# Dependent steps with waits of their own, and all four engines' instruction lists in a new order

**Profiler page.** One profiled execution on the slowest core, in us unless ns is written; L12 is line 12 of the kernel. 1 busy time (PEld: TensorE's weight loads), 2 busy tenths in 40 slices (PEclk: granted clock), 3 DMA queues, 4 the chain that ended last, 5 costly groups with the idle time before them and its releaser, 6 DMA issues.

```text
span 469.2 us, 10398 instructions
## 1 busy us (share of the span) xinstructions
PE 439.5 (94%) x3624; PEld 299.3 (64%) x3624; DVE 396.6 (85%) x1064; ACT 343.0 (73%) x655; POOL 344.1 (73%) x409
## 2 busy tenths in 40 slices
PE   4997999999899999978999998999999999999996
PEld 4754668788466666545646765576658665766664
DVE  2999899686898888899899989999989867478665
ACT  1698886755989787865798478967995776668552
POOL 2754478999665798689868996799979774477552
PEclk9998999999999999999999999999999999999999
DMA  7300101000310000000000000000000000000000
GB/s 231 116 2 28 41 0 36 2 2 6 116 54 2 2 1 1 1 2 1 1 2 1 0 2 2 1 1 1 1 18 9 1 1 22 2 1 2 24 2 22
DMA packets 7635, 8.98 MB, mean 19 GB/s; under 512 B 800, under 2 KB 5408, under 8 KB 7584
## 3 DMA queue, kind: packets, MB, share of 16 engines
q1 hardware_dynamic: 5328, 7.24, 5.0%
q10 hardware_dynamic: 2256, 1.08, 0.8%
HBM read 7.27 MB, written 1.05 MB: 18 GB/s over the span
## 4 chain that ended last, share of the span: by engine, by line
PE 68%; DVE 11%; issue 7%; ACT 6%; POOL 3%; DMA 2%; SPq 1%; DVEq 0%; POOLq 0%; ACTq 0%
PE bank L1678 11%; PE bank L1679 11%; PE bank L1682 11%; PE bank L1705 6%; PE bank L1707 6%; PE bank L1706 6%; PE bank L1835 3%; DVE x L2139 2%; DMA moe_raw<-in_moe 2%; PE bank L1221 2%; DVE b_hid L2113 2%; PE bank L1712 1%; PE bank L1253 1%; PE bank L1755 1%; ACT b_silu L1893 1%
## 5 line engine op out<-in xcount | busy, mean ns | idle before, releaser
L2411 POOL TENSOR_TENSOR b_hid_lo<-b_hid,b_hid_hi 128x512 f16<-128x512 f32 x143 | 171.3, 1210 | 47.4 <-ACT b_hid_hi L1900 45.4
L1893 ACT ACTIVATE b_silu<-bank 128x512 f32<-128x512 f32 x144 | 85.8, 597 | 47.4 <-PE bank L1682 46.8
L2113 DVE SCALAR_TENSOR_TENSOR b_hid<-bank,b_silu 128x512 f32<-128x512 f32 x144 | 97.4, 685 | 27.2 <-ACT b_silu L1893 18.2
L1678 PE MATMUL bank<-x_hi,wsplit 128*128 128x512 f16 x284 | 107.7, 379 | 3.2 <-DVE b_hid L2113 2.9
L1682 PE MATMUL bank<-x_lo,wsplit 128*128 128x512 f16 x284 | 107.6, 379 | 0.0
L1679 PE MATMUL bank<-x_hi,wsplit 128*128 128x512 f16 x284 | 107.6, 379 | 0.0
L1705 PE MATMUL bank<-wsplit,b_hid_hi 128*128 128x128 f16 x576 | 100.1, 219 | 4.7 <-DVE x L2139 4.5
L1900 ACT CAST b_hid_hi<-b_hid 128x512 f16<-128x512 f32 x144 | 88.1, 612 | 19.3 <-DVE b_hid L2113 18.3
L1707 PE MATMUL bank<-wsplit,b_hid_lo 128*128 128x128 f16 x576 | 100.1, 219 | 0.0
L1706 PE MATMUL bank<-wsplit,b_hid_hi 128*128 128x128 f16 x576 | 100.1, 219 | 0.0
L2139 DVE SCALAR_TENSOR_TENSOR x<-bank,b_w_branch,x 128x128 f32<-128x128 f32 x256 | 71.5, 340 | 8.0 <-PE bank L1707 7.7
(11 more groups left out here) (278 smaller groups left out, 880.7 us busy)
## 6 DMA issues: line engine op xcount, KB each, us to landing
moe_raw<-in_moe SPq DMA_DIRECT2D x9, 384.0 KB, 3.3
x<-in_x ACTq DMA_DIRECT2D x4, 256.0 KB, 9.7
normT<-in_xT SPq DMA_DIRECT2D x4, 256.0 KB, 6.4
out<-x SPq DMA_DIRECT2D x3, 256.0 KB, 2.3
wzx<-in_wzx SPq DMA_DIRECT2D x1, 386.0 KB, 8.7
b_w_rkvo<-in_w_rkvo SPq DMA_DIRECT2D x1, 256.0 KB, 3.0
b_w_fk<-in_w_fk SPq DMA_DIRECT2D x1, 256.0 KB, 2.9
b_w_fv<-in_w_fv SPq DMA_DIRECT2D x1, 256.0 KB, 4.0
```

The lines of the kernel that those rows point to most:

```text
L1678: nc.tensor.matmul(dst, hi, x_hi[:, q % 2, :], start=True, stop=False)
L1893: nc.scalar.activation(silu[:, 2 * (u % 2) + blk, :], gate_ps[blk][:, :], ACT.Silu, scale=GU_UNSCALE).then_inc(silu_ready, 1)
L2113: nc.vector.scalar_tensor_tensor(hid[:, 2 * (u % 2) + blk, :], up_ps[blk][:, :], GU_UNSCALE * H_SCALE, silu[:, 2 * (u % 2) + blk, :], ALU. ...
L2411: nc.gpsimd.tensor_tensor(hid_lo[:, slot, :], hid[:, 2 * (u % 2) + blk, :], hid_hi[:, slot, :], ALU.subtract).then_inc(lo_ready, 1)
```

**Timings so far.**

| | us |
|---|---|
| median of 3 runs | 471.5 (469.52 to 472.48) |
| span of the profiled execution | 469.2 |
| TensorE matmul busy | 439.5 (94%) |
| VectorE busy | 396.6 (85%) |
| GpSimd busy | 344.1 (73%) |
| ScalarE busy | 343.0 (73%) |

**Task.**

```python
x = x + mamba(layernorm(x), ...)       # 4 sequences x 512 tokens, width 128
x = x + moe(layernorm(x), ...)         # 8 experts, top 2, and one shared branch
x = x + rwkv(layernorm(x), ...)        # time mix with a scan, then channel mix
x = x + moe(layernorm(x), ...)         # the same experts again
...
# mamba: h = rmsnorm(rope(x @ Wq)); z, xBC, dt = h @ W
#        xBC = silu(conv of 4 taps over tokens); chunked state scan; norm(y * silu(z)) @ W_out + q
# moe:   scores = softmax(x @ gate_w); topk_w, topk_idx = top_k(scores, 2); topk_w /= sum
#        for e: y += w_e * ((silu(x @ w_gate[e]) * (x @ w_up[e])) @ w_down[e]);  y += shared branch
# rwkv:  k, v, r from a time shift; y by a running max, two scans and a quotient; @ Wo
#        channel mix: sigmoid(.) * (square(relu(xk @ Wfk)) @ Wfv)
```

**Modification.** Each joined chain is cut into single steps. A step waits on a semaphore of its own chain, so steps of other chains can be called between them: the three taps of the convolution, the decay and the update of the state, the moments and epsilons of the norms, the routing (thirteen counted steps and four of the total), the scale of the numerator, and the three GpSimd steps of each norm. To have enough semaphores, the second phase takes over those of the first and counts on from where they stood. The lists of TensorE, ScalarE, VectorE and GpSimd are laid out anew in both phases; the arithmetic stays. The count of junk matmuls (`warm_up`, `keep_warm`) is the same, with other places. ScalarE gets a further place between the high half and the second silu, VectorE may run steps beside the last units.

```diff
-                link(last)
+                last.then_inc(x_moments, 1)
+
+            def moments(s):
+                dve.wait_ge(x_moments, 2 * s + 1)
                 for i in range(TPS * s, TPS * (s + 1)):
                     last = nc.vector.bn_aggr(mv[:, i, :], stats[:, i, :])
-                link(last)
+                last.then_inc(x_moments, 1)
+
+            def epsilons(s):
+                dve.wait_ge(x_moments, 2 * (s + 1))
                 nc.vector.tensor_scalar(qeps[:, TPS * s:TPS * (s + 1)], mv[:, TPS * s:TPS * (s + 1), 1], EPS, P * EPS,
                                         ALU.add, ALU.mult)
...
-            def taps(s, b):
+            def tap(s, b, back):
                 t0, t1 = SEQ * s, SEQ * (s + 1)
-                dve.wait_ge(tap0_done, CONV_BLOCKS * s + b + 1)
-                for back in range(1, TAPS):
-                    ins = nc.vector.scalar_tensor_tensor(
-                        xbc[:, b, t0 + back:t1], conv_ps[b % 2][:, 0:SEQ - back],
-                        col(core, "conv_w", TAPS * b + TAPS - 1 - back), xbc[:, b, t0 + back:t1],
-                        ALU.mult, ALU.add)
-                    if back < TAPS - 1:
-                        link(ins)
-                ins.then_inc(conv_done, 1)
+                before = (TAPS - 2) * (CONV_BLOCKS // 2 * s + b // 2)
+                if back == 1:
+                    dve.wait_ge(tap0_done, CONV_BLOCKS * s + b + 1)
+                else:
+                    dve.wait_ge(tapped[b % 2], before + back - 1)
+                ins = nc.vector.scalar_tensor_tensor(
+                    xbc[:, b, t0 + back:t1], conv_ps[b % 2][:, 0:SEQ - back],
+                    col(core, "conv_w", TAPS * b + TAPS - 1 - back), xbc[:, b, t0 + back:t1],
+                    ALU.mult, ALU.add)
+                if back < TAPS - 1:
+                    ins.then_inc(tapped[b % 2], 1)
+                else:
...
+            def decay_state(n):
+                c, s = units[n]
+                dve.wait_ge(dt_act, DECAYS)
+                dve.wait_ge(st_ready, state_no[n - 2] + 1)
+                dve.wait_ge(carried, carried_no[n] + 1)
+                nc.vector.tensor_tensor(heads(state[:, s, :]), heads(state[:, s, :]),
+                                        per_head(decays[:, 2, tile_of(n), :]), ALU.mult).then_inc(state_decayed, 1)
+
             def new_state(n):
                 c, s = units[n]
                 k = state_no[n]
                 if c:
-                    dve.wait_ge(carried, carried_no[n] + 1)
-                    dve.wait_ge(dt_act, DECAYS)
-                    link(nc.vector.tensor_tensor(heads(state[:, s, :]), heads(state[:, s, :]),
-                                                 per_head(decays[:, 2, tile_of(n), :]), ALU.mult))
+                    dve.wait_ge(state_decayed, decayed_no[n] + 1)
                 dve.wait_ge(st_made, k + 1)
...
-            statistics(0)
             copy_wq()
             turn_q(0)
             turn_q(1)
+            statistics(0)
+            moments(0)
             statistics(1)
+            epsilons(0)
+            moments(1)
             turn_q(2)
+            rms_norm_first()
+            epsilons(1)
+            residuals(0)
             statistics(2)
-            rms_norm_first()
+            turn_q(3)
+            tap(0, 0, 1)
+            tap(0, 0, 2)
+            tap(0, 1, 1)
+            tap(0, 0, 3)
+            tap(0, 1, 2)
+            tap(0, 1, 3)
+            moments(2)
             statistics(3)
-            turn_q(3)
             turn_q(4)
-            taps(0, 0)
...
             warm_up(4)
+            keep_warm(0)
+            keep_warm(1)
+            keep_warm(2)
             centre_wq()
             project_q(0)
             project_q(1)
-            keep_warm(0)
-            keep_warm(1)
             project_q(2)
-            keep_warm(2)
+            turn_h(0)
+            project_q(3)
+            project_in(0, 0)
+            project_in(0, 1)
             keep_warm(3)
+            project_z(0)
             keep_warm(4)
             keep_warm(5)
             keep_warm(6)
-            project_q(3)
             keep_warm(7)
-            turn_h(0)
             keep_warm(8)
...
-                link(nc.vector.tensor_tensor(pick, scores[:], all_experts(best[:, 0, :]), ALU.is_equal))
...
+            def route_first(q, k):
+                dve.wait_ge(route_step, route_0 + ROUTE * q + 2 + k)
+                if k == 0:
+                    if q == 0:
+                        dve.wait_ge(rank_ready, EXPERTS + 2)
+                    ins = nc.vector.tensor_tensor(pick, pick, all_tokens(rank[:]), ALU.mult)
+                elif k == 1:
+                    ins = nc.vector.tensor_reduce(best[:, 1, :], pick, AX_X, ALU.max)
+                else:
+                    ins = nc.vector.tensor_tensor(first, pick, all_experts(best[:, 1, :]), ALU.is_equal)
+                ins.then_inc(route_step, 1)
...
-                    if here == ((15, 2), (24, 2), (33, 2), (42, 1))[s]:
-                        share(s, 0)
-                    if here == ((16, 0), (25, 1), (34, 0), (43, 0))[s]:
-                        scan_max(s)
-                    if here == ((15, 2), (25, 1), (34, 2), (43, 1))[s]:
-                        share(s, 1)
...
+                elif here == (24, 2):
+                    share(1, 0)
+                    share(1, 1)
+                elif here == (25, 0):
+                    share(1, 2)
+                    scan_max(1)
+                    carry(1)
+                elif here == (25, 2):
+                    leads(1)
+                elif here == (26, 0):
+                    difference(1)
+                elif here == (26, 1):
+                    mix(0, 0)
+                elif here == (27, 0):
+                    route_shift(3)
+                    route_top(3)
+                    route_exponent(3)
+                    route_equal(3)
+                    mix(0, 1)
+                    route_first(3, 0)
+                    mixed_low(0)
+                elif here == (27, 2):
...
                 if u == UNITS:
                     last_low()
                 if u >= 3:
                     add(u - 3)
+                beside(u, 0)
                 if u < UNITS:
-                    beside(u, 0)
                     hidden(u, 0)
                     beside(u, 1)
...
+            def rstd_of(which, s):
+                ln, k, veps = {"a": (ln_a, 0, veps_a), "b": (ln_b, 1, veps_b), "c": (ln_c, 2, veps_c),
+                               "m": (ln_m2 if s < SEQS else ln_m1, 3, veps_in)}[which]
+                n, own = number(which, s), of_seq(s % SEQS)
+                pool.wait_ge(veps, n + 1)
+                nc.gpsimd.tensor_tensor(ln.rstd[:, own], ln.veps[:, own], core.mhalf[:, own],
```

More of the change, by code:

```diff
@@ L440, in _ @@
[L440 to L443, removed]
+            skip_x(6)
             add_skip(3)
             rms_g(2)
-            weigh_x(7)
[L447 to L453, removed]
+            decay_x(4)
+            decay_x(5)
+            weigh_x(5)
+            weigh_x(6)
+            gating(3)
+            add_skip(4)
+            gating(4)
@@ L720, in _ @@
             statistics(3)
-            turn_q(3)
             turn_q(4)
-            taps(0, 0)
[L724 to L728, removed]
+            tap(0, 2, 1)
+            tap(0, 2, 2)
+            tap(0, 2, 3)
+            tap(0, 3, 1)
+            tap(0, 3, 2)
+            tap(0, 3, 3)
+            epsilons(2)
+            moments(3)
+            tap(1, 0, 1)
+            tap(1, 0, 2)
+            tap(1, 0, 3)
@@ L729, in _ @@
+            epsilons(3)
+            tap(1, 1, 1)
+            tap(1, 1, 2)
+            tap(1, 1, 3)
+            tap(1, 2, 1)
+            tap(1, 2, 2)
+            tap(1, 2, 3)
+            tap(1, 3, 1)
             residuals(1)
-            taps(1, 1)
-            taps(1, 2)
-            taps(1, 3)
+            tap(1, 3, 2)
+            tap(1, 3, 3)
             add_dt_bias()
-            taps(2, 0)
+            tap(2, 0, 1)
+            tap(2, 0, 2)
+            tap(2, 0, 3)
+            finish_dt()
@@ L735, in _ @@
             split_low(0)
-            finish_dt()
-            residuals(2)
             split_low(1)
             split_rows()
-            taps(2, 1)
+            tap(2, 1, 1)
+            tap(2, 1, 2)
+            tap(2, 1, 3)
             mixing(0)
-            taps(2, 2)
-            weigh_decay()
[L744 to L747, removed]
-            residuals(3)
[L749 to L756, removed]
+            tap(2, 2, 1)
+            tap(2, 2, 2)
+            tap(2, 2, 3)
+            joining(0)
+            mixing(1)
+            tap(2, 3, 1)
+            tap(2, 3, 2)
+            tap(2, 3, 3)
+            weigh_decay()
+            mixing(2)
+            residuals(2)
+            joining(1)
+            tap(3, 0, 1)
+            tap(3, 0, 2)
+            tap(3, 0, 3)
+            closing(0)
@@ L757, in _ @@
+            new_state(0)
+            tap(3, 1, 1)
```

(265 more changed lines are left out.)

1554 lines of the change are left out of this document (1050 added, 504 removed).

**Forecast.** TensorE was taken as the bound, busy 439.5 of 469.2 us. From 471.5 us, 4 us (middle), 1 us (start) and 1 us (taps) came off, giving 465.5; collisions gave 1 us back: 466.5 us, range 460 to 473.

**Effect.** Change in run time: +2.1%.

The changed kernel takes 480.31 us (478.71 to 480.90), the kernel before 471.17 us on the same chip. The ratio is 1.0206, with a 95% interval of 1.0167 to 1.0244: 9.1 us slower, where 5 us faster were forecast.

A forecast was written before the change was run, and what follows sets the result against it.

The forecast's parts named there:

- TensorE bounds the kernel, only part of its 29.7 us of idle time can come back: Whole kernel: TensorE is busy 439.5 of 469.2 us, matmuls stay the same, so only part of 29.7 us idle returns.
- The end stays as it is: From the last product at 460.53 us to the last store: this chain of 8.7 us stays unchanged.
- About 2 us from the start and the taps: First phase: 1 us from copying centred query weights first (TensorE waits 4.4 us), 1 us from alternating two blocks' taps.
- A step can now stand where VectorE has time; 4 us come back between 200 and 300 us: Between 200 and 300 us: routing, scans or norms placed where VectorE has time recover 4 of TensorE's 8.4 us idle.
- The strongest way to the other side is long lists with steps ahead of due products, 477 us: In the four new lists: blocked VectorE steps cause ten 1.2 us stops against 6 us gained; chance of slower 0.16.
- The single steps with waits of their own: Throughout VectorE's list: single steps don't shorten its work by much, since each tap, scan and reduction stays.

**Why the prediction was wrong.**

**The main cause: the new places of the second phase, among the expert units.** With the places of that phase put back to the old ones on all four engines, and everything else of the change kept, the kernel took 468.2 us, 0.9960 of the kernel before. The changed kernel takes 1.0206 of it. The new places cost 2.5%, 11.6 us, with an uncertainty of about 2 us; the rest of the change gives 0.4%, 1.9 us.

**Where in the phase.** About half of the loss comes before expert unit 32 and half behind it. With new places only from unit 32 on, all else in the phase old, the cost is 1.5%, 6.9 us. With only the attention steps of the first sequence at their new places it is 4.9 us (473.07 us against 468.2 us). That the two make 11.8 us, near the 11.6 us of the whole, is in part luck: each is uncertain by 1 to 2 us, and the stops of the second run are not those of the changed kernel. But the traces say the same. Set against the kernel with all places old, the changed one is 0.6 us ahead at the first product of the phase (116.4 against 117.0 us), 4.8 us behind at unit 32 (273.0 against 268.3 us) and 11.2 us behind at unit 71 (468.1 against 456.9 us): 5.4 us are lost before unit 32 and 6.4 us from there on.

**How the first part arises.** TensorE's expert units need from VectorE a product, and from GpSimd its low half (the second part of the split product), at short intervals. The new VectorE list has four attention steps at one place, and a product starts 4.6 us after the one before. One of the four takes 1.61 us where it took 0.74 us with the old places, so both the order and a longer step have a part in it. The new GpSimd list has four steps between two low halves, which lie 5.3 us apart. TensorE stops for 1.5 us and for 3.2 us at these points, and then its granted clock drops to 1.2 GHz, which takes another 1.7 us each time. With the running max, the difference and the second scan of the first sequence each moved to a neighbouring place, the stop of 1.5 us and the low clock behind it went, and the kernel was about 2.5 us faster than the changed one (1.0153), which is barely clear of the noise. So this bunch has a part in the loss. For GpSimd's bunch no run shows it: with its steps put back on top, the stop for the low half gave way to new ones of 4.0 and 5.4 us. And four steps ahead of a product are no fixed price: with only the first sequence's attention at the new places the gap was 4.6 us again, and the stop 0.4 us.

**How the late part arises is only partly known.** Seen in the trace, not shown by a run: half norms (VectorE's share of normalising x for the expert units), shifted inputs and mixes of VectorE now run beside GpSimd's operations and take longer. The half norms after, with minimum, median and maximum in ns:

```profile
L2485 DVE TENSOR_SCALAR b_norm<-x,ln_moe_rstd,ln_moe_nbias x8: 337/1172/1199, 275.4 to 427.9; 128x128 f32<-128x128 f32 x8
```

The median before was 340 ns. Over the whole phase these eight take 5.0 us more, the twelve shifted inputs 4.2 us, the eight mixes 2.4 us, and the two steps of the routing that set the scores against their maximum went from 3.2 to 8.1 us. These are sums of durations, which overlap at their ends, and some other steps got shorter; VectorE's busy time rose by 13.0 us. With new places from unit 32 on alone it rose by 7.0 us over all places old (400.8 and 393.8 us). TensorE now waits in two stops, 1.9 us, for half norms; its wait for shifted inputs is no longer than before (1.0 and 1.6 us). Two runs, with new places from unit 32 on, put one chain back on all engines: the one that norms x for the experts, and the one that makes the shifted inputs. With the norm chain back the half norms took 334 ns, but the logits and the transposes of TensorE then came too early for it, and the kernel took 483.49 us. With the shift chain back it took 476.0 us, no less than the 474.8 us with all late places new. So the shares of stretching and of order in the late 6.9 us stay open.

Point by point:

- "TensorE bounds the kernel, only part of its 29.7 us of idle time can come back": right as a bound, but one-sided. The idle time grew to 34.3 us, and the low clock took 3.4 us more in two drops in the second phase. The prediction saw a clock near full speed and took it for given.
- "The end stays as it is": right, 8.7 us before and 8.6 us after.
- "About 2 us from the start and the taps": the sign and size held. The first product of the second phase starts 1.6 us earlier (116.4 in place of 117.9 us). The waits for the taps' results fell from 2.8 to 2.0 us; the wait of 4.4 us for the weights gave way to ones of 1.0 us for a load and 2.6 us for a norm. No run separates the two terms.
- "A step can now stand where VectorE has time; 4 us come back between 200 and 300 us": this is the step that failed. Of the 8.4 us that TensorE idled there, 7.8 us are still idle, and the low clock takes 1.7 us on top. That steps can be placed singly says nothing about where they were placed. VectorE was busy for 47.2 of 50 us there, and the new list bunches steps ahead of due products. The places in the whole diff showed it: four attention steps at (16, 1), two scans at (19, 0), which then took 2.2 us each, four steps of GpSimd at (19, 2). The prediction quoted no place of these.
- "The strongest way to the other side is long lists with steps ahead of due products, 477 us": this was the mechanism in the first half of the loss, and the whole came to 9.1 us over the kernel before in place of about 6 (ten stops of 1.2 us less the 6 us gained from 471.5 us make 477.5 us). It was given a chance of 0.16 and the range ended at 473 us. The price left out the low clock after a stop, stops on GpSimd's side and the stretched VectorE operations.
- The single steps with waits of their own, taken by the prediction as nearly free, are: with them, the new first phase and the old places of the second the kernel took 0.9960 of the kernel before.

**What to carry to other kernels.**

When lists are laid out anew, read from the diff what now stands between two steps that the bounding engine waits for, and add up its durations from the trace: here four steps and a gap of 4.6 us, where the unit needs two products in about 3.9 us (the spacing of the last units). Check the same for each engine that feeds it. And when a step moves, look at those that feed it or need it, on every engine: three kernels that moved only some of them were 1.028 to 1.030 of the kernel before. A stop of the bounding engine can cost its own length and, through the clock, 1.7 us more; stops of up to 2.6 us here also came without that.

**What the runs showed of the hardware.**

**Some VectorE operations take as long as the GpSimd operation that they meet.** Around 275 us of the profile after, VectorE and then GpSimd:

```profile
275.41 2.13 DVE L2485 TENSOR_SCALAR b_norm<-x,ln_moe_rstd,ln_moe_nbias 128x128 f32<-128x128 f32 x2
```

```profile
275.30 1.03 POOL L3050 TENSOR_TENSOR b_step_h<-b_hT 128x512 f32<-128x512 f32 x1
276.30 2.27 POOL L3035 TENSOR_TENSOR b_hid_lo<-b_hid,b_hid_hi 128x512 f16<-128x512 f32 x2
```

Two half norms of 0.34 us take 2.13 us, about as long as the two GpSimd operations that began at 275.30 and 276.30 us. The products, which read one input from PSUM, keep their 0.66 to 0.69 us in all runs. The Trainium skill (SBUF — State Buffer, section "Who interferes with whom") says that such an operation of VectorE can take a pair of ports that it shares with GpSimd, and that the engine which comes second waits until the other's whole instruction is done; the trace agrees, with 1172 against 340 ns. The same is seen in turns where two scans of VectorE meet GpSimd's products:

```profile
197.71 2.23 DVE L2565 TENSOR_TENSOR_SCAN b_bb<-b_expo 128x512 f32<-128x512 f32 x1
199.87 2.22 DVE L2570 TENSOR_TENSOR_SCAN b_aa<-b_expo,b_e2v 128x512 f32<-128x512 f32 x1
```

```profile
197.59 1.27 POOL L3066 TENSOR_TENSOR b_e2v<-b_expo,b_v_sb 128x512 f32<-128x512 f32 x1 [0.37 <-ACT b_expo L2092]
198.82 2.18 POOL L3071 TENSOR_TENSOR b_y2v<-b_expo,b_v_sb 128x512 f32<-128x512 f32 x1
200.97 2.18 POOL L3077 TENSOR_TENSOR b_den<-b_expo,b_bb 128x512 f32<-128x512 f32 x1
```

The first scan ends 1.1 us after GpSimd's first product does, GpSimd's second product 1.1 us after that scan, and so on by turns: the two scans and the two GpSimd operations behind the first last about 1 us longer than alone (1.2 to 1.3 us).

**The clock can fall after a stop.** After stops of 1.5 and 3.2 us TensorE ran at 1.2 GHz for part of the next two stretches, 1.7 us of lost clock each. Stops of 1.2 us in the kernel before had no drop behind them in the second phase, and neither had the one of 1.1 us at 203 us in the kernel after. The length of one stop doesn't decide it. With VectorE's two bunches of the first sequence spread, a stop of 2.6 us at 208 us had no drop behind it (granted 1.00 between 205 and 220 us), and the clock fell at 326 us (0.96 granted between 300 and 340 us) behind two stops of 0.9 and 1.0 us that left it at full speed in the kernel after. With only the first sequence's attention at the new places, a stop of 2.2 us at 200 us had none either.
